# Second layer of a four-layer fp32 image kernel: both spatial convolutions put behind half of the first pointwise product, the softmax of the routes put beside the rows transforms

### What does this kernel compute?

```python
r = relu(conv1x1(x, rw_fc1)); r = relu(conv1x1(r, rw_conv)); r = conv1x1(r, rw_fc2)
routeing = softmax(r.mean(axis=(2, 3)).reshape(Bn, NF, MED), axis=1)          # NF = 4, MED = 512
s = relu(conv3x3(x, sp_fc1)); s = conv3x3(s, sp_fc2)
spatial_routeing = softmax(s.mean(axis=(2, 3)).reshape(Bn, NF, MED), axis=1)
xp = star_scale * square(relu(einsum('bhwc,mc->bhwm', xc, w_pw1))) + star_bias
xf = rfft2(xp)
weight = einsum('bfc,hwf->bhwc', routeing, cw)
out = xp * spatial_weight + irfft2(xf * weight)
out = einsum('bhwm,dm->bhwd', out, w_pw2)
```

### Which lines change?

On TensorE the 16 tiles of pw1 and of the rows transform are no longer one loop. The order is now: pw1 of image 0, the convolution of both images, chunk 0, five rows transforms, chunks 1 to 4, three rows transforms, then pw1 of image 1 with chunks 5 to 9, the turning of the logits and the rows transforms of image 1 between. The rows transforms use three banks (4 to 6), since bank 7 now gathers the logits. One spectrum stands in front of the turning of the routes and four behind it; the six `keep_clock` matmuls there are gone.

VectorE pads the images by two, makes the column parts of both images ahead of all squares, and turns `filters` (moved into the buffer of chunk 1) behind chunk 1 and ahead of the squares of image 1. The squares of tiles 14 and 15 stand within the softmax. ScalarE does the rectifying of image 1, the copies of the logits and the exponential in between the copies of the rows. SyncE loads chunks 3 to 7 as soon as buffers allow; chunks 8 and 9 follow the eight bounces of image 0; `V` of image 0 is read back before the bounces of image 1. The column parts of image 1 lie where the second half of `xp` will be, so pw1 of image 1 waits for the convolution (`s_spd`).

```diff
-ROWS_BEHIND = 7
+ROWS_BANKS = 3
+CHUNK_SEM = [0, 1, 2, 3, 3, 4, 5, 6, 0, 2]
+CHUNK_LANDED = [16, 16, 16, 32, 32, 16, 16, 16, 32, 32]
...
-        filters = words(L, 1536)[0:PARTS * NF].bitcast(BF16)
...
+        filters = stream[1][0:PARTS * NF, 0:1536].bitcast(BF16)
...
+        column_parts = [words(at, 4096).rearrange("p (k a y x) -> p k a y x", k=2, a=4, y=H) for at in (o, o + 2 * 8192 + 4096)]
+        halves_of_v0 = [words(o + 2048 * j, 2048) for j in range(2)]
...
+        chunk_at = stream + [U[1].rearrange("p t c -> p (t c)")[:, j * 2048:(j + 1) * 2048] for j in range(2)]
+        chunk_at += [words(z_base + 3072, 2048)] + halves_of_v0 + [stream[0], stream[2]]
...
+            sp.wait_ge(s_cwe, 1)
+            for c in (3, 4):
+                sp.dma_start(chunk_at[c], w["fc2_w"][c]).then_inc(s_str[CHUNK_SEM[c]], 16)
+            sp.wait_ge(s_parts, parts_base + 17)
+            sp.dma_start(chunk_at[5], w["fc2_w"][5]).then_inc(s_str[CHUNK_SEM[5]], 16)
+            sp.wait_ge(s_sp, 4)
+            for c in (6, 7):
+                sp.dma_start(chunk_at[c], w["fc2_w"][c]).then_inc(s_str[CHUNK_SEM[c]], 16)
             for b in range(B):
                 for t in range(WT):
                     sp.wait_ge(s_f1e, WT * b + t + 1)
                     sp.dma_start(w["bounce"][0, b, :, t, :], U[b][:, t, :]).then_inc(s_uo[b], 16)
-            for b in range(B):
+                if b == 0:
+                    for c, used in ((8, 0), (9, 2)):
+                        sp.wait_ge(s_fc2c, used + 1)
+                        sp.dma_start(chunk_at[c], w["fc2_w"][c]).then_inc(s_str[CHUNK_SEM[c]], 16)
+                    sp.wait_ge(s_fc2c, 8)
                 sp.wait_ge(s_uo[b], 16 * WT)
...
+            def pw1(i):
...
+                else:
+                    pe.wait_ge(s_spd, spd_base + 4)
+                    pe.wait_ge(s_pw1r, i - 3)
...
+            def rows_transform(n):
...
+                if n >= ROWS_BANKS:
+                    pe.wait_ge(s_f1e, n - ROWS_BANKS + 1)
+                pe.matmul(psum[:, 4 + n % ROWS_BANKS, :], dft[:, 0], xp[:, n, :], start=True, stop=True).then_inc(s_f1, 1)
...
+                if c == 0:
+                    pe.wait_ge(s_spd, spd_base + 2)
+                    pe.wait_ge(s_rmean, 1)
+                elif c == 1:
+                    pe.wait_ge(s_u, 1)
+                pe.wait_ge(s_str[CHUNK_SEM[c]], CHUNK_LANDED[c])
...
+            for n in range(5):
+                rows_transform(n)
+            for c in range(1, 5):
+                fc2_chunk(c)
+            for n in range(5, WT):
+                rows_transform(n)
+            for j in range(3):
+                pw1(WT + j)
+                fc2_chunk(5 + j)
+            for j in range(2):
+                pw1(11 + j)
+                rows_transform(WT + j)
+                fc2_chunk(8 + j)
+            pw1(13)
+            rows_transform(10)
+            turn_logits()
+            pw1(14)
+            rows_transform(11)
+            pw1(15)
+            for n in range(12, TILES):
+                rows_transform(n)
...
-            for i in range(4, NS):
-                spectrum(i)
-            keep_clock(4, 3)
-
+            pe.wait_ge(s_pw1r, TILES)
+            spectrum(0)
+            pe.wait_ge(s_f1e, TILES)
             pe.wait_ge(s_rd, 1)
...
-            keep_clock(2, 3)
+            for i in range(1, NS):
+                spectrum(i)
...
+            dve.wait_ge(s_cwe, 1)
+            dve.wait_ge(s_fc2c, 2)
+            for j in range(2):
+                me.link(v.tensor_copy(filters, filters32))
+                me.link(v.scalar_tensor_tensor(filters32, filters, part_mask[:, j:j + 1], filters32, ALU.mult, ALU.add))
+            v.tensor_copy(filters, filters32).then_inc(s_fil, 1)
+            for i in range(WT, TILES - 2):
+                square(i)
...
+            square(TILES - 2)
             dve.wait_ge(s_re, 1)
...
             ins.then_inc(s_rd, 1)
+            square(TILES - 1)
...
+            for n in range(WT):
+                copy_rows(n)
+            for i in range(WT, 12):
+                rectify_pw1(i)
+            copy_rows(8)
+            rectify_pw1(12)
+            copy_rows(9)
+            copy_logits()
+            rectify_pw1(13)
+            copy_rows(10)
+            rectify_pw1(14)
+            exponentiate_logits()
+            copy_rows(11)
+            rectify_pw1(15)
+            for n in range(12, TILES):
+                copy_rows(n)
```

More of the change, by code:

```diff
@@ L301, in mixer_kernel @@
         s_cwe = sem("l1_spectra_ready")
-        s_str = [sem(f"l1_stream_{j}") for j in range(NCB)]
+        s_str = [sem(f"l1_stream_{j}") for j in range(7)]
         s_fc1, s_fc1r, s_cv, s_cvr = sem("fc1"), sem("fc1_relu"), sem("conv"), sem("conv_relu")
@@ L894, in _ @@
                 pe.matmul(psum[:, 4 + c, :], convw, sr_act[:, c * BANK:(c + 1) * BANK], start=True, stop=True).then_inc(s_cv, 1)
[L896 to L913, removed]
@@ L915, in _ @@
-            pe.wait_ge(s_w1b, 48)
-            pe.wait_ge(s_pw1r, TILES)
-            pe.wait_ge(s_parts, parts_base + 9)
-            def fc2_chunk(c):
-                pe.wait_ge(s_str[c % NCB], 16 * (c // NCB + 1))
+            def pw1(i):
+                b, t = divmod(i, WT)
+                if i < 4:
+                    pe.wait_ge(s_fc1r, i + 1)
+                elif i < WT:
+                    pe.wait_ge(s_pw1r, i - 3)
+                else:
+                    pe.wait_ge(s_spd, spd_base + 4)
+                    pe.wait_ge(s_pw1r, i - 3)
+                for k in range(HALVES):
+                    m = pe.matmul(psum[:, i % 4, :], Zc1[:, 2 * k + b, t::WT], pw1w[:, k], start=(k == 0), stop=(k == 1))
+                m.then_inc(s_pw1, 1)
@@ L921, in fc2_chunk, with turn_logits @@
                 for f in range(NF):
-                    m = pe.matmul(psum[32 * f:32 * (f + 1), 4, :], means[:, c, :], chunk_at[c % NCB][:, f * MED:(f + 1) * MED],
+                    m = pe.matmul(psum[32 * f:32 * (f + 1), 7, :], means[:, c, :], chunk_at[c][:, f * MED:(f + 1) * MED],
                                   start=(c == 0), stop=(c == 9))
                 m.then_inc(s_fc2c, 1)
+            def turn_logits():
+                pe.wait_ge(s_lgc, 1)
+                for km in range(KM):
+                    m = pe.transpose(psum[:, 7, km * P:(km + 1) * P], lg_rows[:, km * P:(km + 1) * P], ident)
+                m.then_inc(s_lgt, 1)
@@ L926, in _ @@
+            for i in range(WT):
+                pw1(i)
+            pe.wait_ge(s_w1b, 48)
+            pe.wait_ge(s_parts, parts_base + 9)
+            pe.wait_ge(s_cvr, 4)
             for b in range(B):
                 if b == 1:
-                    pe.wait_ge(s_f1e, TILES)
+                    pe.wait_ge(s_pw1r, WT)
                 for part in PART_ORDER:
@@ L1335, in group_norm, with pad_image @@
                     return
-                for i in range(3 if layer == 0 else 4):
-                    v.tensor_scalar(z_inner(i), Xi[:, i], grs[:, i:i + 1], gnb[:, i:i + 1], ALU.mult, ALU.add).then_inc(s_z, 1)
+                if layer == 0:
+                    for i in range(3):
+                        pad_image(i)
+            def pad_image(i):
+                v.tensor_scalar(z_inner(i), Xi[:, i], grs[:, i:i + 1], gnb[:, i:i + 1], ALU.mult, ALU.add).then_inc(s_z, 1)
             def newton(r, var, t):
@@ L1532, in _, with square @@
             v.tensor_scalar(minus_taps, minus_taps, 0.5, None, ALU.mult).then_inc(s_parts, 1)
[L1533 to L1535 removed]
+            pad_image(1)
+            pad_image(3)
+            dve.wait_ge(s_z, 7)
+            make_column_parts(1)
+            def square(i):
                 dve.wait_ge(s_pw1r, i + 1)
                 v.tensor_tensor(xp[:, i, :], xp[:, i, :], xp[:, i, :], ALU.mult).then_inc(s_sq, 1)
[L1538 to L1549 removed]
+            me.link(v.memset(means, 0.0))
+            dve.wait_ge(s_cvr, 4)
+            me.link(v.tensor_tensor(means[:, 0, 0:2], racc[:, 0:4:2], racc[:, 1:4:2], ALU.add))
+            v.tensor_scalar(means[:, 0, 0:2], means[:, 0, 0:2], 1.0 / PIX, None, ALU.mult).then_inc(s_rmean, 1)
+            for i in range(WT):
+                square(i)
             span = [(0, 31), (0, 32), (1, 32)]
```

94 lines of the change are left out of this document (32 added, 62 removed).

### What does the profiler show before the change?

One profiled execution on the slowest core, in us unless ns is written; L12 is line 12 of the kernel. 1 busy time (PEld: TensorE's weight loads), 2 busy tenths in 40 slices (PEclk: granted clock), 3 DMA queues, 4 the chain that ended last, 5 costly groups with the idle time before them and its releaser, 6 DMA issues.

```text
span 749.5 us, 9182 instructions
## 1 busy us (share of the span) xinstructions
PE 678.3 (91%) x3590; PEld 375.2 (50%) x3590; DVE 557.1 (74%) x656; ACT 329.9 (44%) x488; POOL 345.7 (46%) x200
## 2 busy tenths in 40 slices
PE   3969998999999999997999989999699988988896
PEld 2755777789964664432215654444533233334332
DVE  6998989978749939222552334899999998993698
ACT  4825810001013442122542122699879858643362
POOL 6820029999915551000000004269998969920060
PEclk9989999999999999999999999999899999999999
DMA  6059300675007028443264002000000000000002
GB/s 199 1 87 141 55 0 1 92 112 132 1 1 256 14 99 322 141 168 141 85 224 141 1 1 88 1 0 1 1 1 1 2 1 0 1 1 1 14 1 112
DMA packets 37768, 49.53 MB, mean 66 GB/s; under 512 B 2644, under 2 KB 26004, under 8 KB 36396
## 3 DMA queue, kind: packets, MB, share of 16 engines
q1 hardware_dynamic: 37724, 48.94, 24.2%
HBM read 28.19 MB, written 10.49 MB: 52 GB/s over the span
## 4 chain that ended last, share of the span: by engine, by line
PE 57%; DVE 26%; POOL 8%; ACT 3%; issue 3%; DMA 2%; SPq 0%; DVEq 0%; POOLq 0%
DVE psum L435 13%; PE psum L867 6%; PE psum L939 5%; PE psum L1181 4%; PE psum L1052 4%; PE psum L1153 4%; PE psum L904 4%; POOL arena L2195 3%; PE psum L809 3%; PE psum L753 3%; PE psum L1037 2%; POOL arena L2209 2%; PE psum L782 2%; PE psum L956 2%; PE psum L875 2%
## 5 line engine op out<-in xcount | busy, mean ns | idle before, releaser
L435 DVE SCALAR_TENSOR_TENSOR psum<-arena,psum 128x1024 f32<-128x1024 f32 x123 | 158.4, 1288 | 3.9
L2284 POOL TENSOR_TENSOR arena<-arena 128x1024 f32<-128x1024 f32 x76 | 151.4, 2031 | 12.2 <-ACT arena L2023 12.0
L867 PE MATMUL psum<-arena 128*128 128x128 f32 x800 | 92.8, 274 | 7.0 <-DVE arena L513 5.8
L2023 ACT ACTIVATE arena<-arena 128x1024 f32<-128x1024 f32 x80 | 92.1, 1183 | 8.3 <-POOL arena L2284 8.2
L513 DVE TENSOR_TENSOR arena<-arena,psum 128x2048 f32<-128x2048 f32 x37 | 82.0, 2280 | 15.6 <-PE psum L867 12.6
L867 PEld LDWEIGHTS psum<-arena 128*128 128x128 f32 x800 | 86.9, 141 | 13.3 <-DVE arena L513 10.7
L1153 PE MATMUL psum<-arena 64*64 64x512 f32 x648 | 79.8, 610 | 2.2 <-ACT arena L2065 1.8
L2243 POOL MEMSET arena<- 128x864 f32 x1 | 0.8, 832 | 173.9 <-DVE arena L1616 173.9
L513 POOL TENSOR_TENSOR arena<-arena 128x2048 f32<-128x2048 f32 x13 | 47.0, 3645 | 1.3 <-PE psum L867 1.2
L1153 PEld LDWEIGHTS psum<-arena 64*64 64x64 f32 x648 | 22.5, 132 | 45.9 <-issue 45.9
L1069 PE MATMUL psum<-arena 128*128 128x512 f32 x96 | 41.5, 593 | 1.0 <-ACT arena L1800 1.0
(11 more groups left out here) (257 smaller groups left out, 1243.5 us busy)
## 6 DMA issues: line engine op xcount, KB each, us to landing
arena<-fc_w_dram SPq DMA_DIRECT2D x10, 1024.0 KB, 9.3
bounce<-arena SPq DMA_DIRECT2D x32, 256.0 KB, 2.0
arena<-bounce SPq DMA_DIRECT2D x32, 256.0 KB, 5.0
arena<-arena SPq DMA_DIRECT2D x16, 480.0 KB
arena<-x_dram SPq DMA_DIRECT2D x4, 512.0 KB, 4.8
out_dram<-arena SPq DMA_DIRECT2D x3, 512.0 KB, 2.6
arena<-sp_w_dram SPq DMA_DIRECT2D x1, 1152.0 KB
arena<-arena SPq DMA_DIRECT2D x8, 140.0 KB
```

The costliest lines, as they stand in the source:

```text
L435: return eng.scalar_tensor_tensor(dst, tap_view(t, a, b), wt, filter_acc, ALU.mult, ALU.add)
L867: m = pe.matmul(psum[:, 4 * hf + xx // 4, xx % 4 * P:(xx % 4 + 1) * P], prods[n % NB][:, xx * P:(xx + 1) * P], ident, start=(first and xx ...
L2023: a.activation(tap_tmp(n).rearrange("p (y x) -> p y x", y=H), tap_view(t, tap, b), ACT.Copy, scale=col("dw2_w", t * K5 + tap)).then_inc(s_ ...
L2284: g.tensor_tensor(dst, dst, tap_tmp(n), ALU.add).then_inc(s_ta, 1)
```

### What were the times without the change?

| | us |
|---|---|
| median of the runs (3) | 753.44 |
| the runs | 753.44, 753.78, 747.35 |
| the profiled execution, its own time | 751.19 |
| its span, first to last instruction | 749.5 |

### What happened to the run time?

The edit saved 1.3% of the run time.

The changed kernel takes 740.92 us (median of 4 runs, 740.06 to 741.37), the kernel before beside it 752.79 (4 runs): a ratio of 0.9868, 95% interval 0.9838 to 0.9898. The profiled execution has a span of 738.9, against 749.5: 10.6 us. The time came out as forecast, but its two parts did not: the loop opens 8.5 us earlier, not 10.3, and 2.1 us more were gained far behind it.

A forecast was written before the change was run, and what follows sets the result against it. Bound by TensorE's own stream except 28.40 us between convolution and loop: 11.7 us of losses less 1.3 of waits give 10.4. Loop 10.3 earlier: 751.2 - 10.3 = 740.9, stated as 741.5 us, range 737 to 748.

The forecast's parts named there:

- Ahead of the end of the convolution: Up to the convolution's end at 299.6: nothing gained or lost, image 1's pads and column parts hidden under it.
- The losses named: Between convolution and loop: idling 5.8 us, keep_clock 4.4, half clock 1.5; together 11.7 us could go.
- The clock rival: Between convolution and loop: TensorE's clock falls in the new order too, 742.4 to 743.9, say 743 us; chance 0.07.
- The stream's 44.4 us: TensorE's work from the convolution's end to the loop, without waits: tiles, transforms, chunks, turnings and spectra sum to 44.4 us.
- The waits: TensorE up to the loop: 1.0 us ahead of the last rows transform, 0.3 at spectra 3 and 4, together 1.3.
- I let the gain through whole: The loop and all behind it: order, durations and relative waits stay, so the 10.3 us gain reaches the end.
- Rivals 1 to 3: Before the loop: falling clock, 743 us, 0.07; late chunk 8 or squares, 744-748, 0.13; softmax still last, 750-752, chance 0.04.
- Rival 4: VectorE's filters ahead of image 1's squares stretch: twice the duration loses 11.2 us, the pads' factor gives 766; chance 0.06.

The follow-up runs named there:

- no late loads: The kernel before without the loads of fc2 chunks 7 to 9, which reuse the weights of chunks 0 to 2: 746.31 us, ratio 0.9952.
- softmax behind: The changed kernel with the turning of the logits and the softmax moved behind the last rows transform: 748.94 us, ratio 0.9962 to the kernel before.
- long filters: The changed kernel with seven more copies of filters on VectorE: 758.45 us, ratio 1.0120 to the kernel before.
- three-runs order: The changed kernel with the chunks in three runs (0; 1 to 7; 8 and 9) instead of seven: 742.01 us, again 742.66 us.
- The last experiments: The changed kernel with 3, 6 or 12 matmuls on unused data between spectra and loop: 744.38, 749.20 and 750.58 us.

### Why was the prediction right, step by step?

**Ahead of the end of the convolution: right.** It ended at 299.2 (299.6), pads and column parts of image 1 hidden under it. One reading in it was off: the column parts of image 0 with their weights were ready at 253.3 instead of 250.1, which left 5.5 us ahead of the convolution's start at 258.76 instead of 9.

**The losses named: right.** Late chunks with their half clock were 6.3 us (no late loads), the softmax on the path 3.5 (softmax behind); measured in different kernels, together 9.8 of the 11.7 counted; the full clock behind the convolution is seen in the window of the changed kernel. The clock rival did not come: the 0.74 and 0.37 that TensorE waits did not lower it. Half clock did stand behind the 11.57 us of waiting in the long filters, as behind the stretch at 44%. The Trainium skill's warning ("TensorE: Matmul & The Clock Gate", HAM oscillation) agrees with these two; it did not come true at 0.74.

**The stream's 44.4 us: mis-sized, 46.7.** The step that failed is "pw1 of image 1, 8 x 1.72 = 13.8, and 16 rows transforms of 0.86, 13.8". By starts, less the bracket, the eight tiles took 15.3 and the transforms 14.6, 2.3 together more; chunks, turnings and spectra took 9.6, 2.3 and 4.9 as counted (9.6, 2.25, 4.9). The prices came from runs of one kind, and the new order changes the kind at nearly every step. The alternation was charged once, to the chunks (0.10 each), and not to what stands next to them. The three-runs order gives 1.4 of the 2.3 back, nearly all of it in the tiles; its other 0.6 come from the chunks, which had been priced rightly. The 0.8 of the transforms stay, and their cause is not shown. The sum closes: 11.7 of losses less 1.1 of waits and 2.3 of stream are 8.3, and the stage gave 8.2.

**The waits: right.** 1.11 in place of 1.3: 0.74 ahead of the last transform (1.0) and 0.37 at spectra 3 and 4 (0.3). VectorE at tile 8 of the changed kernel, where the forecast had a reserve of 1.0 to 1.4 (timeline):

```profile
316.37 1.75 DVE L1617 CAST arena<-arena 24x3072 bf16<-24x3072 f32 x1
318.05 1.28 DVE L1577 TENSOR_TENSOR arena<-arena 128x512 f32<-128x512 f32 x2
```

and GpSimd's scaling of that tile:

```profile
318.82 1.15 POOL L2311 TENSOR_SCALAR arena<-arena 128x512 f32<-128x512 f32 x1 [48.37 <-DVE arena L1577]
```

The filters end at 318.1 as worked out, 12.2 us beside an idle GpSimd; tile 8 is scaled by 319.97 (forecast 319.6 to 320.0). It was wanted at 321.82 instead of 321.0, as the stream ran late by 0.8, so the reserve was 1.9. The Trainium skill's rule ("SBUF — State Buffer", Who interferes with whom) would have had it ready at 321.0 if three squares stood in a row. Only two did, since the third waited for ScalarE: the scaling began beside the second and took 1.15 us instead of 0.77. In the long filters four stood in a row, and it took 2.19, ending 0.5 us behind the last square. By the rule it would have ended 0.77 behind the row's last square, at 320.1 and 334.4; it ended at 319.97 and 334.14, so both agree within 0.3 us. What kept it harmless here was the number of squares that were ready. Chunk 8 was issued at 312.2 and not waited for.

**"I let the gain through whole": wrong by 2.1, which hid the error of the stage by luck.** 10.6 us of span are 0.4 that the second layer began earlier (fc1 at 234.68 instead of 235.05), 8.2 of the stage, and 2.1 that lie in the third layer: 0.4 ahead of the eight matmuls (629.28 against 620.36 is 8.9), whose cause is open, and 1.7 in them (5.40 against 3.70). The last experiments showed that the 1.7 come neither with the work of the changed kernel there nor with its earlier start; whether other executions of the two kernels would show them too is open. Without the 2.1 the profiled execution would have stood near 742.7, still in the range. So errors of +2.1 in the stage (47.8 instead of 45.7), -0.4 ahead of it and -2.1 behind it cancelled, and 741.5 against 740.92 looks better than the working was.

**The rivals.** Rivals 1 to 3 did not come. Rival 4's place is real, and its price was too low: with about twice the filters the stage lost 14.4 us instead of 11.2.

### What carries over to other kernels?

Price a step of TensorE by rows in which it stands behind the same neighbour as in the new order: a tile that costs 1.72 us in a run cost 1.95 to 2.05 behind a narrow product, and fine interleaving pays only where it removes a wait larger than that. Matmuls that merely hold the clock should be dropped together with the wait that they cover, not by themselves. Where a single profiled execution shows a gain far behind the edited stage, look at the granted clock there in several kernels before the edit is credited with it.

### What did the runs show of the hardware?

The granted clock fell to half in the same eight matmuls, behind the same wait of 1.43 to 1.44 us, in five of thirteen profiled executions and not in the other eight; the loop's last rounds fell in five of thirteen. What the traces show just ahead of the eight does not tell the cases apart. So a difference of 2 us between two profiles is within what the clock does with the same work in the same order.

A scaling on GpSimd that started beside a row of squares on VectorE, which read their tile twice, ended behind the last of them: 2.19 us beside four, 1.15 beside two, 0.77 alone. A row of ready squares on the one engine thus delayed a single urgent instruction on the other.
